# Attention scores from 64 rows in alternating array halves, and idle bf16 products around the maxima

### What is the reference?

```python
h = concatenate([tok(x), txt], axis=1)                 # 64 x 164 x 128
h = h + attn(layernorm(h))                             # rope on q and k, 8 heads of 16
# ffn: with x = layernorm(h)
q, k, v = (layernorm(x, ln1) @ w for w in (wq, wk, wv))
p = softmax(einsum('bqhd,bkhd->bhqk', q, k) * dh ** -0.5)
x = x + einsum('bhqk,bkhd->bqhd', p, v) @ wo
# two of 64 experts for each row of layernorm(x, ln2), capacity CAP = 656, gelu, gates
return h + x + moe_out
```

### What does the change do?

A score product reads 64 partitions instead of 128, rows 0 to 63 for heads 0 and 1 and rows 64 to 127 for heads 2 and 3 of each group of four, and the heads are dealt to the banks in the order 0, 2, 1, 3, so that neighbouring products lie in different halves of the array. `weighted` reads the exponentials in the matching order. `idle_products` multiplies the bf16 view of the identity with 512 columns of zeros into bank 3 of a parity, and nobody reads the result. In a half with `la == 1` it is called with 3 behind the projection, 3 behind `weighted`, 2 and 3 behind the last two `max_scores`, and 3 behind `max_turn`; with `la == 0`, 2 behind `weighted` and 2 behind `max_turn`.

```diff
+HEAD_OF = (0, 2, 1, 3)
...
                 for g in range(2):
-                    for j in (2 * half, 2 * half + 1):
-                        ins = pe.matmul(bank(p, j, HALF, g * N, (g + 1) * N), keys[p][:, j, g, s * HALF:(s + 1) * HALF],
-                                        qm[p][:, g, :], start=True, stop=True)
+                    for b in (2 * half, 2 * half + 1):
+                        j = HEAD_OF[b]
+                        r = 64 * (j // 2)
+                        ins = pe.matmul(bank(p, b, HALF, g * N, (g + 1) * N),
+                                        keys[p][r:r + 64, j, g, s * HALF:(s + 1) * HALF], qm[p][r:r + 64, g, :],
+                                        start=True, stop=True)
...
-                        for j in range(4):
+                        for b in range(4):
+                            j = HEAD_OF[b]
                             ins = pe.matmul(ps[32 * j:32 * j + 32, 4 * p, g * N:(g + 1) * N], va[p][:, s, 4 * g + j, :],
-                                            pT[p][:, s, 2 * j + g, :], start=(s == 0), stop=(s == 1))
+                                            pT[p][:, s, 2 * b + g, :], start=(s == 0), stop=(s == 1))
                 ins.then_inc(o_ps[p], 1)
+
+            def idle_products(p, count):
+
+                for _ in range(count):
+                    pe.matmul(bank(p, 3, 128, 0, 512), ident[:, :].bitcast(BF16)[:, 0:128],
+                              zeros[:, :].bitcast(BF16)[:, 0:512], start=True, stop=True)
...
                     project(lp, 1, lnum)
+                    idle_products(lp, 3)
                     for s in range(2):
                         for i in range(2):
                             max_scores(lp, 1, lnum, s, i)
+                            if heavy and s == 1:
+                                idle_products(hp, 2 + 1 * i)
                         if heavy and s == 0:
                             weighted(hp, ha, hn)
+                            idle_products(hp, 3)
...
                     if heavy:
                         weighted(hp, ha, hn)
+                        idle_products(hp, 2)
...
                     max_turn(lp, la, lnum)
+                    if heavy:
+                        idle_products(hp, 3 if la == 1 else 2)
```

### What does the profiler show before the change?

The page is one execution under the profiler, slowest core; times in us unless marked ns, Lnnn a source line. Parts: engine busy times, 40 slices in busy tenths (PEclk is TensorE's granted clock), DMA queues, the critical chain, the costliest instruction groups (busy, mean ns, idle before and its releaser), DMA issues.

```text
span 3026.0 us, 57900 instructions
## 1 busy us (share of the span) xinstructions
PE 2446.7 (81%) x19616; PEld 2134.6 (71%) x19616; DVE 1720.6 (57%) x5227; ACT 1012.4 (33%) x1887; POOL 1537.6 (51%) x1759
## 2 busy tenths in 40 slices
PE   4568888888888888888888888888499999999970
PEld 3457767777767776776777777777388888888860
DVE  3357777777777777777777777777312121212119
ACT  0023444334433444344433443444222222222210
POOL 0225555556555555555555655555444545444540
PEclk8778888889888888898888988888699999999995
DMA  6910000000000000000000000000123223233327
GB/s 182 225 37 14 11 14 14 15 10 11 13 17 10 11 11 13 10 8 9 10 12 8 9 9 13 8 9 8 43 79 87 86 79 93 80 89 93 92 54 198
DMA packets 161733, 135.90 MB, mean 45 GB/s; under 512 B 45974, under 2 KB 132692, under 8 KB 161704
## 3 DMA queue, kind: packets, MB, share of 16 engines
q1 hardware_dynamic: 67016, 80.24, 9.2%
q10 hardware_dynamic: 53184, 43.16, 5.6%
q0 software_dynamic: 41504, 12.13, 2.2%
HBM read 85.58 MB, written 71.29 MB: 52 GB/s over the span
## 4 chain that ended last, share of the span: by engine, by line
PE 39%; DVE 20%; issue 17%; POOL 8%; ACT 6%; DMA 5%; SPq 2%; DVEq 1%; POOLq 1%; ACTq 0%
PE ps L555 14%; POOL choice_y L1013 6%; PE ps L614 6%; PE ps L565 5%; PE ps L622 5%; DMA choice_y<-rt,eu 4%; DVE rt L1214 4%; DVE mx L1126 3%; PE ps L595 3%; PE ps L568 2%; DVE qkb L1222 2%; PE ps L604 2%; DVE qm L1267 2%; ACT big L780 2%; ACT qkb L821 2%
## 5 line engine op out<-in xcount | busy, mean ns | idle before, releaser
L555 PE MATMUL ps<-qm,keys 128*82 128x164 f32 x4096 | 742.1, 336 | 66.9 <-DVE qm L1267 66.9
L555 PEld LDWEIGHTS ps<-qm,keys 128*82 128x82 f32 x4096 | 633.1, 170 | 98.8 <-issue 58.4
L780 ACT ACTIVATE big<-ps 82x656 f32<-82x656 f32 x512 | 363.8, 710 | 789.5 <-PE ps L555 789.5
L1013 POOL DMA_INDIRECT choice_y<-rt,eu x384 | 365.9, 953 | 404.9 <-DVE rt L1320 303.3
L1126 DVE TENSOR_REDUCE mx<-ps 82x4 f32<-82x656 f32 x512 | 411.8, 835 | 127.8 <-PE ps L595 121.0
L967 POOL DMA_INDIRECT slots_x<-x,scu x256 | 367.1, 1434 | 111.2 <-issue 111.2
L867 ACT ACTIVATE big<-ps,b1c 128x656 f32<-128x656 f32 x256 | 206.7, 807 | 557.5 <-PE ps L732 557.5
L743 PE MATMUL ps<-spare,big 128*128 128x128 f32 (+1 forms) x3072 | 365.2, 277 | 1.5 <-DVE rt L1320 1.5
L743 PEld LDWEIGHTS ps<-spare,big 128*128 128x128 f32 (+1 forms) x3072 | 335.0, 176 | 15.9 <-issue 1.7
L732 PE MATMUL ps<-keys,spare 128*128 128x328 f32 x1024 | 328.3, 469 | 17.1 <-DVE keys L1296 14.2
L1305 DVE TENSOR_SCALAR em<-number 128x5 f32<-128x5 f32 x64 | 11.0, 172 | 573.4 <-DMA choice_y<-rt,eu 573.2
(11 more groups left out here) (144 smaller groups left out, 3328.2 us busy)
## 6 DMA issues: line engine op xcount, KB each, us to landing
spare<-in_w SPq DMA_DIRECT2D x128, 256.0 KB, 2.6
slots_x<-zeros ACTq DMA_DIRECT2D x4, 5289.0 KB, 51.3
spare<-slots_x SPq DMA_DIRECT2D x64, 322.5 KB
choice_y<-zeros ACTq DMA_DIRECT2D x32, 328.0 KB
store<-in_x SPq DMA_DIRECT2D x64, 108.0 KB
choice_y<-rt,eu POOLq DMA_INDIRECT x384
big<-choice_y ACTq DMA_DIRECT2D x16, 320.0 KB
spare<-choice_y ACTq DMA_DIRECT2D x16, 320.0 KB
```

Source lines behind the costliest of these rows:

```text
L555: ins = pe.matmul(bank(p, j, HALF, g * N, (g + 1) * N), keys[p][:, j, g, s * HALF:(s + 1) * HALF], qm[p][:, g, :], start=True, stop=True)
L780: act.activation(pT[p][:, s, 4 * half:4 * half + 4, :].rearrange("p (b g) n -> p b (g n)", b=2), R[p][0:HALF, 2 * half:2 * half + 2, 0:2 * ...
L1013: pool.indirect_dma_start(choice_y[:, :], bass.IndirectOffsetOnAxis(ap=eu[p][0:m, c:c + 1], axis=0), ey[p][0:m, c, :], None, bounds_check= ...
```

### How fast was the old version?

| what | value |
|---|---|
| median of 3 runs | 3027.03 us (3024.83 to 3045.42) |
| profiled execution, span | 3027.72 us, 3026.0 us |
| TensorE busy | 2446.7 us (81%) |
| VectorE, GpSimd, ScalarE busy | 1720.6, 1537.6, 1012.4 us |
| mean granted TensorE clock | 0.882 of full speed |
| chain that ended last, by engine | PE 39%, DVE 20%, issue 17%, POOL 8%, ACT 6% |
| score products (L555) | 4096 instructions, 742.1 us busy, 14% of the chain |
| 328-column fp32 products of the experts (L732) | 1024 instructions (512 products), 328.3 us busy |

### What happened to the run time?

Change in run time: +1.5%.

The changed kernel took 3076.99 us (median of 4 runs, 3062.41 to 3089.83) against 3027.79 us of the kernel before: a ratio of 1.0149, 95% interval 1.0089 to 1.0209. The forecast was 2900 us, with 0.06 for slower.

What follows compares the result with a forecast made beforehand. TensorE was taken as the largest share of the last-ending chain, with halves tied to VectorE, ScalarE and GpSimd. About 0.8 us in one kind, 1.2 us in the other: 4 us per four halves, times 32, 128 us; 2900 us, range 2800 to 2985.

Steps and rivals of the forecast that it cites:

- Four products in 0.65 us, the first batch 1.8 us shorter, the later ones 0.6 us each: Score products on TensorE: alternating 64-row halves overlap, four take about 0.65 us; first batch shrinks 1.8 us, later three 0.6 each.
- The chain behind the residual sum moves up by 1.2 us in the second-attention halves, by 0.5 to 1.0 us in the others: Chain behind VectorE's wait for the output projection: about 1.2 us earlier with a second-attention light part, otherwise 0.5 to 1.0.
- The clock may fall in the new wait for the normalized rows; half the price of that, 0.6 us, is charged: TensorE finishes early, waits some 2 us for normalized rows; the clock may fall and slow the projection: 0.6 us charged.
- Fourteen idle products in a second-attention half fit its gaps and cost 0.2 us: Idle products on TensorE: about 0.25 us each, fourteen make 3.5 us, about the size of the half's gaps; 0.2 us charged.
- the way to the other side that the prediction did name: Clock falls in each half's new wait, idle products cost twice: net 0.5 us a half lost, 3090 us; slower: 0.06.
- maxima's transposes 0.35 us shorter at full clock: Transposes for the maxima on TensorE, 0.81 us before, run at full clock: 0.35 us less.

### Why was the prediction wrong?

The main cause of the 1.5% is the clock of TensorE. (A half, below, is one step of the pipeline over images, from one start of VectorE's sum for the queries, `qm`, to the next; a second-attention half prepares the second attention of one image while TensorE finishes an attention of another.) The 64-row alternating scores took out array work that had been holding the clock up, and gave back little time, since a second-attention half lasts 16.2 to 16.3 us at full clock with short scores as with long ones. With the 64-row scores as the only change the kernel took 3117.05 us, 3.1% more than before, at a mean granted clock of 0.73 in the attention stage instead of 0.88. With the idle products as the only change it took 2990.19 us, 1.3% less, at 0.99. Multiplied, the two ratios give 1.017, near the 1.0149 of both together.

**Four products in 0.65 us, the first batch 1.8 us shorter, the later ones 0.6 us each.** Right in kind, somewhat too good. Four products took 0.79 us alone and 1.35 us for two batches in a row (2.39 us before), and all scores together fell from 742.1 to 406.6 us busy. But the first batch had taken 2.45 us at the lower clock and took 1.31 us with all 128 rows in a half of the same kernel that began at full clock: of the 1.66 us that it lost, 1.1 us are the clock's and 0.5 us the shorter products'. The Trainium skill, page "TensorE: Matmul & The Clock Gate", section "Part 3: Packing small matmuls — row/col tiling", says that products in different tiles of the array run concurrently; the 1.35 us against 2.39 us agree. With neighbours in the same half of the array, eight instructions took 1.31 to 1.34 us at full clock, as 128-row products do (sixteen in a row 1.97 us).

**The chain behind the residual sum moves up by 1.2 us in the second-attention halves, by 0.5 to 1.0 us in the others.** This step failed. The 1.23 us that VectorE waited for the output projection came from a half whose first batch ran at the lower clock (17.52 us long). The other kind of second-attention half began at full clock in the kernel before, lasted 15.98 us, and had no such wait. VectorE and TensorE in that half (989.19 to 1005.17 us):

```profile
992.72 0.41 DVE L1118 TENSOR_TENSOR h<-ps,hin 82x256 f32<-82x256 f32 x1
995.26 0.60 DVE L1107 TENSOR_SCALAR xh<-h,mv,rs 82x128 f32<-82x128 f32 x2 [1.22 <-POOL rs L932]
995.91 0.36 PE L542 MATMUL ps<-ident,xh 82*128 82x82 f32 x2 [0.24 <-DVE xh L1107]
```

VectorE's own row (the two largest logits, the residual sum, the statistics), GpSimd's power and the normalization end 6.7 us after the half starts, and with the short scores they end at 6.7 us too. Scores that end earlier only make TensorE wait: 1.32 us for the normalized rows, where such a half had 0.24 us. At full clock the second-attention halves took 16.2 to 16.3 us with long scores as with short ones. What the short scores are worth with the clock held up shows in the two kernels at a clock of 0.99: 2990.19 us with 128-row scores and idle products, and 2960.35 us with 64-row scores and nine more idle products that fill both waits. That is about 30 us, not 128, and all of it lies in the first-attention halves (14.21 and 13.54 us against 13.86 and 12.98 us).

**The clock may fall in the new wait for the normalized rows; half the price of that, 0.6 us, is charged.** The wait came (1.32 us, forecast some 2 us), the mechanism was named, and the size and the reach were wrong. Only the projection was charged, and only in the second-attention halves. In one such half of the changed kernel the clock stayed at the lower level for 13 us, through projection, maxima, weighted sum and idle products, and the half took 20.9 us instead of 16.2 us. Eleven of the 64 second-attention halves lasted over 19 us. One of the two kinds of first-attention half loses too (15.07 us against 14.56 us), behind a wait of up to 1.5 us for the maxima's bf16 operand `qkb` that the prediction did not see: there the weighted sum took 2.4 us instead of 1.3 us. Five idle products ahead of the wait for the normalized rows took 54 us off, four more in the wait for `qkb` another 62 us, and the clock rose from 0.89 to 0.99. So the low clock that those waits let in cost the changed kernel about 117 us (3076.99 less 2960.35). The 2960.35 us lie inside the range forecast for the change, but not for the reason forecast: about 38 of the 67 us under the kernel before are what the idle products gave with long scores. The kernel before had a mean clock of 0.88 as well, but its slow stretches lay on scores and transposes at the start of a half, partly beside VectorE's work.

**What the forecast left out altogether: rows.** It counted only how long TensorE waits. With 64-row scores dealt in order, so that neighbours don't overlap, the kernel took 3299.01 us against 2990.19 us with 128-row scores in the same order, and in one stretch TensorE was busy 24.13 of 25.20 us at a granted clock of 0.56. Not all else was equal there (a pair of batches took 1.97 us instead of 2.39 us), but of two stretches in the same kind of half, both busy about 80%, the clock fell in the one with 64-row scores and held at 1.00 in the other. When the nine products that fill the waits read 64 rows instead of 128 (and four of them wrote another bank), 2960.35 us became 3024.09 us. The Trainium skill, page "TensorE: Matmul & The Clock Gate", section "Part 1: The HAM clock gate (the "warmup" mystery)", says that the low clock is the default and that activity releases it, by how busy TensorE has been. The traces agree that activity releases it, since added idle products raised the clock from 0.88 to 0.99. They disagree if busy is read as busy time: the 25.20 us at 0.56 were 96% busy.

**Fourteen idle products in a second-attention half fit its gaps and cost 0.2 us.** Nearly right at full clock: the half that lasted 15.97 us in the kernel before took 16.32 us in the kernel with the idle products as its only change. At the lower clock three of them took 1.46 us instead of 0.82 us and lay ahead of the maxima's scores. Taking out eight of the fourteen brought the change from 3076.99 to 3027.18 us, although the clock fell from 0.89 to 0.84. So the way to the other side that the prediction did name, a clock that falls in the new wait and idle products that then cost twice as much, is a large part of what happened; its time of 3090 us was close, and its chance of 0.06 was too small. The closeness is partly luck: it priced the idle products only, while the shorter scores, which it took for a gain in every case, lose 3.1% without any of them. The remaining term, maxima's transposes 0.35 us shorter at full clock, was right where the clock held (0.81 us became 0.50 us).

What stays open: two halves with the same waits of 1.32 and 0.58 us went opposite ways (16.2 and 20.9 us), and the rows do not say why the clock fell in only one. The 64-row fills did the work of full ones in the first wait and nothing in the second; whether that is due to the narrow products behind the second, or to the other bank, is not shown. That the loss in the in-order kernel (309 us) is larger than in the alternating one is not explained in its size either; a likely part is that the longer scores run at the lower clock there (sixteen instructions in 3.66 us in one half).

### What carries over to other kernels?

Where the granted clock moves between its levels within a loop, count a saving on TensorE twice: the time that it takes off, and the array work that it takes away from the clock. A faster product that ends in a wait for another engine can be a loss; look at which engine ends each stage at full clock before pricing it. If short products are wanted, fill the waits that they open with full-height products (128 rows) in a free bank, and check the halves one by one: a mean clock of 0.88 went with second-attention halves of at most 17.6 us, and one of 0.89 with some of 20.9 us.

### What did the runs show of the hardware?

- The granted clock follows not only whether TensorE is busy: in the same order and at nearly equal length, scores of 64 rows gave 0.82 in the attention stage and scores of 128 rows 0.99.
- Once low, the clock stayed low for 13.2 us at 99% busy, 5.6 us of it on full-height idle products of 512 columns.
- Products in the two 64-row halves overlap in fp32: sixteen instructions in 1.35 us against 2.39 us.
- Products of zeros raise the clock: the idle products multiply an identity with zeros, and with them alone the clock was 0.99 and the kernel 1.3% faster.
